# New order of all queues and transfers, with output-projection chunks 1 and 7 split into a rounded part and a remainder

### What does this kernel compute?

```python
def attn(x):                      # a cumulative mix, then a gated unit
    q, k, v = split(rms(x) @ w_qkv.T); q, k = rms(q), rms(k)
    w = exp(k)
    y = sigmoid(q) * (cumsum(w * v) / (cumsum(w) + 1e-6))
    u, g = split(y @ w_swiglu.T)
    return x + u * silu(g) @ w_out.T

def xattn(x, ctx):                # 16 heads, 8 kv heads, of 128
    h = ln(x)
    q, k, v, qx = [fp8(h / scale_m) * scale_m @ w_m.T * w_scale_m for m in ("q", "k", "v", "qx")]
    kx, vx = split(ctx @ w_kv_x.T)
    core = gqa(head_ln(q), head_ln(k), v); xout = gqa(head_ln(qx), head_ln(kx), vx)
    cat = concatenate([core, xout])               # 4096 channels
    return fp8(cat / proj_smooth) @ wproj.T * (proj_in_scale * proj_w_scale)

def ffn(x):                       # top 2 of 8 experts, rank 16 changes to W1 and W2
    ...
    return mix @ W2 + combine.sum(-1) * b2 + l2

x = layernorm(x + attn(x)); x = layernorm(x + xattn(x, ctx)); x = layernorm(x + ffn(x))
```

### What was edited?

The order of the transfers and of every engine's queue is another one. The projection chunks 7 and 1 join `SPLIT`, so that only chunk 0 is multiplied in fp32. More remainders are computed on GpSimd (13 pieces, before 4; of these five, before one, have a scale), fewer on VectorE (25, before 30). VectorE takes over five of the sums of the output rounding and both of GpSimd's in the input rounding, the copy of the transposed context, and two more of the copies of v. `LAST_OF` is written in another form with the same values. In the queues below GpSimd's is whole, TensorE's is cut to a stretch, and the others are left out.

```diff
-CHUNKS = [("qkv", 0), ("qkv", 1), ("ug", 0), ("ug", 1), ("out", 0), ("k", 0), ("vx", 0), ("q", 0), ("k", 1), ("kx", 0), ("ug", 2), ("v",
-    0), ("out", 1), ("q", 1), ("ug", 3), ("q", 2), ("v", 1), ("q", 3), ("proj", 0), ("q", 6), ("q", 4), ("kx", 1), ("proj", 4), ("q",
-    5), ("vx", 1), ("proj", 1), ("q", 7), ("w1", 0), ("w2", 1), ("proj", 2), ("proj", 3), ("w1", 1), ("proj", 5), ("proj", 6), ("a2",
-    0), ("b1", 0), ("proj", 7), ("low", 0), ("w2", 0)]
-SPLIT = [("k", 0), ("q", 0), ("v", 0), ("q", 1), ("k", 1), ("q", 2), ("v", 1), ("q", 3), ("q", 4), ("q", 6), ("q", 7), ("q", 5),
-    ("proj", 2), ("proj", 4), ("proj", 3), ("proj", 5), ("proj", 6)]
-LOWS = {"dve": [("q", 0, 1), ("k", 0, 1), ("q", 0, 0), ("k", 0, 0), ("v", 0, 0), ("v", 0, 1), ("q", 1, 0), ("k", 1, 0), ("k", 1, 1),
-    ("q", 2, 0), ("q", 2, 1), ("q", 3, 1), ("q", 3, 0), ("v", 1, 1), ("v", 1, 0), ("q", 4, 1), ("q", 4, 0), ("q", 7, 0), ("q", 7, 1),
-    ("q", 6, 1), ("q", 6, 0), ("q", 5, 1), ("q", 5, 0), ("proj", 2, 0), ("proj", 3, 0), ("proj", 5, 0), ("proj", 4, 1), ("proj", 4, 0),
-    ("proj", 6, 0), ("proj", 6, 1)], "pool": [("q", 1, 1), ("proj", 2, 1), ("proj", 3, 1), ("proj", 5, 1)]}
+CHUNKS = [("qkv", 0), ("qkv", 1), ("q", 0), ("vx", 0), ("ug", 1), ("kx", 0), ("ug", 0), ("ug", 2), ("out", 0), ("k", 0), ("q", 1), ("k",
+    1), ("ug", 3), ("out", 1), ("q", 2), ("q", 3), ("v", 0), ("v", 1), ("q", 4), ("q", 7), ("q", 5), ("vx", 1), ("proj", 0), ("kx", 1),
+    ("proj", 3), ("proj", 2), ("q", 6), ("w1", 0), ("proj", 1), ("proj", 6), ("w2", 0), ("w1", 1), ("proj", 4), ("b1", 0), ("low", 0),
+    ("proj", 7), ("proj", 5), ("a2", 0), ("w2", 1)]
+SPLIT = [("q", 0), ("q", 1), ("k", 0), ("k", 1), ("q", 2), ("q", 3), ("v", 0), ("v", 1), ("q", 4), ("q", 5), ("q", 6), ("q", 7), ("proj",
+    1), ("proj", 2), ("proj", 3), ("proj", 4), ("proj", 7), ("proj", 6), ("proj", 5)]
+LOWS = {"dve": [("q", 0, 1), ("q", 0, 0), ("q", 1, 1), ("q", 1, 0), ("k", 0, 0), ("k", 1, 0), ("q", 2, 1), ("q", 2, 0), ("k", 0, 1), ("v",
+    0, 1), ("q", 3, 1), ("v", 1, 0), ("v", 1, 1), ("q", 4, 1), ("q", 5, 1), ("q", 5, 0), ("q", 7, 0), ("q", 7, 1), ("proj", 1, 1), ("q",
+    6, 1), ("proj", 2, 1), ("proj", 3, 0), ("proj", 3, 1), ("proj", 4, 1), ("proj", 6, 0)], "pool": [("k", 1, 1), ("q", 3, 0), ("v", 0,
+    0), ("q", 4, 0), ("q", 6, 0), ("proj", 1, 0), ("proj", 2, 0), ("proj", 4, 0), ("proj", 7, 1), ("proj", 5, 1), ("proj", 5, 0), ("proj",
+    6, 1), ("proj", 7, 0)]}
...
-KEPT_V = {"dve": [("vx", 0, 0), ("vx", 0, 1), ("v", 0, 0)], "act": [("vx", 1, 0), ("vx", 1, 1), ("v", 1, 0), ("v", 0, 1), ("v", 1, 1)]}
-CAT_SUMS = {"dve": [4, 7, 8, 9, 10, 12, 13], "pool": [0, 1, 2, 3, 5, 6, 11, 14, 15]}
-FRONT_SUMS = {"dve": [(0, 0), (1, 0)], "pool": [(0, 1), (1, 1)]}
+KEPT_V = {"dve": [("vx", 1, 0), ("v", 0, 0), ("vx", 1, 1), ("v", 0, 1), ("v", 1, 0)], "act": [("vx", 0, 0), ("vx", 0, 1), ("v", 1, 1)]}
+CAT_SUMS = {"dve": [0, 2, 3, 4, 5, 6, 7, 8, 10, 11, 12, 15], "pool": [1, 9, 13, 14]}
+FRONT_SUMS = {"dve": [(0, 0), (0, 1), (1, 0), (1, 1)], "pool": []}
...
-LAST_OF = [UNIT_OF[PHASES - 1, t] for t in range(SEQS)]
+LAST_OF = [max(n for n, (_, s) in enumerate(ORDER) if s == t) for t in range(SEQS)]
...
                 load_weights(sp, 0)
                 load_weights(sp, 1)
                 sp.dma_start(ctx_in[:], a["ctx"]).then_inc(ctx_loaded, 16)
-                load_weights(sp, 2)
-                load_weights(sp, 3)
+                for n in range(2, 8):
+                    load_weights(sp, n)
                 sp.dma_start(vec[:], a["vec"]).then_inc(vec_loaded, 16)
-                load_weights(sp, 4)
-                for n in range(5, len(CHUNKS)):
+                for n in range(8, len(CHUNKS)):
                     load_weights(sp, n)
                 for t in range(SEQS):
                     sp.wait_ge(z_done, t + 1)
...
                 turn_heads(pe, ("kx", 0, 1))
                 gate_up(pe, 10)
+                turn_in(pe, 0)
+                project(pe, ("vx", 0, 1))
                 mix_down(pe, 8)
                 gate_up(pe, 11)
+                gate_up(pe, 12)
                 mix_down(pe, 9)
-                gate_up(pe, 12)
-                mix_down(pe, 10)
                 project(pe, ("q", 0, 0))
-                mix_down(pe, 11)
                 project(pe, ("k", 0, 0))
                 gate_up(pe, 13)
-                turn_heads(pe, ("kx", 0, 0))
+                mix_down(pe, 10)
+                project(pe, ("k", 1, 0))
+                mix_down(pe, 11)
+                gate_up(pe, 14)
+                gate_up(pe, 15)
                 project(pe, ("q", 1, 0))
-                gate_up(pe, 14)
                 mix_down(pe, 12)
-                gate_up(pe, 15)
-                project(pe, ("k", 1, 0))
-                project(pe, ("q", 2, 0))
+                turn_heads(pe, ("q", 0, 0))
                 mix_down(pe, 13)
-                turn_heads(pe, ("k", 0, 0))
-                turn_heads(pe, ("q", 0, 0))
                 mix_down(pe, 14)
                 mix_down(pe, 15)
+                project(pe, ("q", 2, 0))
+                turn_heads(pe, ("k", 0, 0))
+                turn_heads(pe, ("kx", 0, 0))
+                project(pe, ("q", 3, 0))
+                turn_heads(pe, ("q", 1, 0))
+                turn_in(pe, 1)
                 score(pe, 0)
+                project(pe, ("vx", 1, 0))
+                project(pe, ("kx", 1, 0))
+                score(pe, 1)
+                turn_heads(pe, ("k", 1, 0))
+                project(pe, ("q", 0, 1))
+                turn_heads(pe, ("q", 2, 0))
+                project(pe, ("k", 0, 1))
                 project(pe, ("v", 0, 0))
-                turn_heads(pe, ("q", 1, 0))
-                project(pe, ("kx", 1, 0))
-                project(pe, ("q", 3, 0))
-                turn_in(pe, 1)
-                score(pe, 1)
                 turn_probs(pe, 0)
-                project(pe, ("vx", 1, 0))
+                project(pe, ("q", 1, 1))
+                project(pe, ("vx", 1, 1))
+                turn_heads(pe, ("q", 0, 1))
+                turn_heads(pe, ("k", 0, 1))
+                project(pe, ("k", 1, 1))
+                turn_probs(pe, 1)
+                score(pe, 2)
...
                     done = pool.memset(rank[:, e:e + 1], float(EXPERTS - e))
                 done.then_inc(rank_done, 1)
                 mean_x_of(pool)
+                root_x(pool)
                 root_kq(pool, 0, 0)
                 root_kq(pool, 0, 1)
-                root_x(pool)
                 root_kq(pool, 1, 0)
                 root_kq(pool, 1, 1)
                 head_root(pool, ("kx", 0, 1))
-                split_low(pool, ("q", 1), 1)
+                split_low(pool, ("k", 1), 1)
+                mixed_root_of(pool, 0)
                 head_root(pool, ("kx", 0, 0))
-                mixed_root_of(pool, 0)
+                split_low(pool, ("q", 3), 0)
                 head_root(pool, ("q", 0, 0))
-                round_sum(pool, 0, 1)
                 head_root(pool, ("k", 0, 0))
+                head_root(pool, ("k", 1, 0))
                 head_root(pool, ("q", 1, 0))
+                mixed_root_of(pool, 1)
                 head_root(pool, ("q", 2, 0))
-                head_root(pool, ("k", 1, 0))
-                mixed_root_of(pool, 1)
+                head_root(pool, ("q", 3, 0))
+                split_low(pool, ("v", 0), 0)
+                head_root(pool, ("kx", 1, 0))
                 normalise(pool, 0)
-                head_root(pool, ("q", 3, 0))
-                head_root(pool, ("kx", 1, 0))
-                round_sum(pool, 1, 1)
+                head_root(pool, ("q", 0, 1))
+                head_root(pool, ("k", 0, 1))
                 normalise(pool, 1)
-                head_root(pool, ("k", 0, 1))
-                head_root(pool, ("q", 0, 1))
+                split_low(pool, ("q", 4), 0)
                 head_root(pool, ("q", 1, 1))
+                head_root(pool, ("q", 4, 0))
                 head_root(pool, ("k", 1, 1))
                 head_root(pool, ("q", 2, 1))
                 normalise(pool, 2)
-                cat_add(pool, 0)
-                head_root(pool, ("q", 4, 0))
-                cat_add(pool, 1)
+                split_low(pool, ("q", 6), 0)
                 normalise(pool, 3)
                 head_root(pool, ("q", 7, 0))
+                cat_add(pool, 1)
+                head_root(pool, ("q", 3, 1))
                 normalise(pool, 4)
-                head_root(pool, ("q", 3, 1))
                 head_root(pool, ("q", 5, 0))
                 normalise(pool, 5)
-                cat_add(pool, 2)
                 head_root(pool, ("q", 4, 1))
-                split_low(pool, ("proj", 2), 1)
+                split_low(pool, ("proj", 1), 0)
+                split_low(pool, ("proj", 2), 0)
                 normalise(pool, 6)
-                cat_add(pool, 3)
-                head_root(pool, ("q", 5, 1))
                 head_root(pool, ("q", 6, 0))
                 normalise(pool, 7)
```

(220 more changed lines are left out.)

533 lines of the change are left out of this document (228 added, 305 removed), and 11 rows, old and new, of tables (PROJECTED, TURNS).

### What did one profiled run look like?

One profiled execution on the slowest core, in us unless ns is written; L12 is line 12 of the kernel. 1 busy time (PEld: TensorE's weight loads), 2 busy tenths in 40 slices (PEclk: granted clock), 3 DMA queues, 4 the chain that ended last, 5 costly groups with the idle time before them and its releaser, 6 DMA issues.

```text
span 198.4 us, 3794 instructions; the slowest of 8 cores (191.3 to 198.4 us)
## 1 busy us (share of the span) xinstructions
PE 183.0 (92%) x1088; PEld 150.3 (76%) x1088; DVE 149.5 (75%) x437; ACT 128.9 (65%) x380; POOL 93.6 (47%) x129
## 2 busy tenths in 40 slices
PE   5898998999869999999999999999998699999990
PEld 5456768798656757768788789799887589999970
DVE  0009559597488989999999999998998955865573
ACT  3235567489478999999699998888741422444320
POOL 2032025705525673886679779673344503523321
PEclk9999999999969999999999999999999969999997
DMA  6999970134999940000000650082000000000000
GB/s 128 269 309 334 349 259 30 34 116 128 260 330 281 383 169 0 3 0 3 0 0 0 243 186 1 0 297 78 0 3 2 2 0 0 3 0 5 0 26 26
DMA packets 6355, 21.12 MB, mean 106 GB/s; under 512 B 704, under 2 KB 1088, under 8 KB 6336
## 3 DMA queue, kind: packets, MB, share of 16 engines
q1 hardware_dynamic: 6336, 20.89, 32.8%
HBM read 20.62 MB, written 0.26 MB: 105 GB/s over the span
## 4 chain that ended last, share of the span: by engine, by line
PE 48%; POOL 17%; DVE 13%; issue 11%; DMA 7%; ACT 3%; POOLq 0%; SPq 0%; DVEq 0%; ACTq 0%
POOL head_rstd L1336 7%; PE turn L354 6%; PE region L575 5%; PE p_last L625 4%; PE region L547 4%; DMA raw<-in_q 4%; PE region L669 3%; POOL fsum L1354 3%; POOL probs L1348 3%; DMA raw<-in_qkv 3%; PE cum L591 3%; PE region L559 3%; PE cum L607 3%; PE region L511 3%; DVE head_stats L1607 2%
## 5 line engine op out<-in xcount | busy, mean ns | idle before, releaser
L1336 POOL TENSOR_TENSOR head_rstd<-head_rstd,half_neg 128x4 f32<-128x4 f32 x24 | 28.3, 1181 | 2.0
L1075 ACT ACTIVATE probs<-cum,negmax 128x128 f32<-128x128 f32 x64 | 22.8, 383 | 6.0 <-DVE negmax L1653 6.0
L1348 POOL TENSOR_TENSOR probs<-probs,precip 128x512 f32<-128x512 f32 x16 | 17.8, 1113 | 17.1 <-DVE precip L1658 17.1
L1057 ACT ACTIVATE qn<-region,head_shift,head_rstd 128x128 f32<-128x128 f32 x64 | 24.3, 486 | 1.3 <-DVE head_shift L1615 1.3
L1335 POOL TENSOR_SCALAR head_rstd<-head_stats 128x4 f32<-128x4 f32 x24 | 7.0, 292 | 28.6 <-DVE head_stats L1607 28.4
L547 PEld LDWEIGHTS region<-yt,raw 128*128 128x128 f32 x128 | 16.3, 191 | 2.1 <-issue 1.6
L354 PE MATMUL turn<-ident,qn 128*128 128x128 f32 x96 | 14.8, 286 | 2.6 <-ACT qn L1057 2.6
L547 PE MATMUL region<-yt,raw 128*128 128x128 f32 x128 | 16.9, 276 | 0.0
L1370 POOL TENSOR_TENSOR part<-act,weight 128x128 f32<-128x128 f32 x16 | 7.9, 499 | 18.6 <-ACT act L1120 10.2
L354 PEld LDWEIGHTS turn<-ident,qn 128*128 128x128 f32 x96 | 12.0, 147 | 5.1 <-ACT qn L1057 3.3
L1075 ACT ACTIVATION_READ_ACCUMULATOR probs<-cum,negmax 128x1 f32 x64 | 14.2, 222 | 0.0
(11 more groups left out here) (227 smaller groups left out, 528.2 us busy)
## 6 DMA issues: line engine op xcount, KB each, us to landing
raw<-in_q SPq DMA_DIRECT2D x8, 512.0 KB, 9.4
raw<-in_proj SPq DMA_DIRECT2D x8, 512.0 KB, 5.4
raw<-in_ug SPq DMA_DIRECT2D x4, 512.0 KB, 12.8
raw<-in_w SPq DMA_DIRECT2D x4, 512.0 KB, 5.9
raw<-in_out SPq DMA_DIRECT2D x2, 512.0 KB, 14.8
raw<-in_k SPq DMA_DIRECT2D x2, 512.0 KB, 12.9
raw<-in_vx SPq DMA_DIRECT2D x2, 512.0 KB, 12.4
raw<-in_kx SPq DMA_DIRECT2D x2, 512.0 KB, 12.5
```

Source lines behind the costliest of these rows:

```text
L1057: done = act.activation(qn[:, NORM[item] % QN_RING, h, :], heads[:, h, :], ACT.Identity, bias=head_shift[:, n, h:h + 1], scale=head_rstd[: ...
L1075: done = act.activation(probs[:, n % 2, h, :], p_score[:, h, :], ACT.Exp, bias=negmax[:, n % 2, h:h + 1], accum_out=psums[:, n % 2, h:h + 1])
L1336: pool.tensor_tensor(rstd, rstd, half_neg[:, 0:UNIT], ALU.pow).then_inc(rooted, 1)
L1348: pool.tensor_tensor(probs[:, n % 2], probs[:, n % 2], precip[:, n % 2, :].unsqueeze(2).to_broadcast([P, UNIT, P]), ALU.mult).then_inc(p_n ...
```

### How long did it take before?

| what | us |
|---|---|
| time before, median of 3 (lowest, highest) | 210.31 (210.15, 210.62) |
| span of the profiled execution, slowest core (core 7) | 198.4 |
| spans of the other seven cores | 191.3 to 194.6 |
| TensorE busy, core 7 | 183.0 (92%) |
| VectorE busy | 149.5 (75%) |
| ScalarE busy | 128.9 (65%) |
| GpSimd busy | 93.6 (47%) |
| HBM read | 20.62 MB |

### Faster or slower?

Run time went down by 4.0%.

| | before | changed |
|---|---|---|
| time, median of 4 executions each | 210.47 us (210.15 to 210.82) | 201.41 us (200.83 to 203.75) |
| ratio, 95% interval | | 0.9601 (0.9506 to 0.9696) |
| spans of the eight cores, profiled execution | 191.3 to 198.4 us | 196.1 to 199.3 us (its time: 201.16 us) |
| TensorE, VectorE, GpSimd busy, slowest core | 183.0, 149.5, 93.6 us | 178.0, 160.5, 100.2 us |

The recorded time fell by 9.1 us. The spans say the opposite: seven of the eight cores became 3 to 7 us longer in the profiled execution, and only core 7 became shorter, 198.4 to 197.6 us. In each of the four executions of the changed kernel, the time is 1.8 to 1.9 us above the longest span. So a kernel whose longest span is 198.4 us should take about 200 us, not 210.

A forecast was written before the change was run, and what follows sets the result against it. The prediction took TensorE to bound the kernel's middle, loosely, with VectorE and GpSimd close beside it. Splits 3.0 plus transfers 1.5 minus GpSimd's delays 1.2 made 3.3 us less: 207.0 us, range 203.8 to 210.4 us.

The forecast's parts named there:

- 3.3 us less, 207.0 us: Whole kernel: 3.0 us for the splits plus 1.5 us for the transfers minus 1.2 us for GpSimd's added work.
- I count 3.0 us: Output projection: splitting chunks 7 and 1 shortens four TensorE units, 3.1 us, the last by 0.6 more; counted as 3.0.
- what holds VectorE holds TensorE: Between 80 and 124 us on core 7: TensorE, busy 42.95 of 44 us, is held by whatever holds VectorE or GpSimd.
- I count 1.5 us: From 46 us on core 7: q2 and q3 ahead of gate/up weights shrink a 7.35 us transfer wait; 1.5 us gained.
- I charge 1.2 us: GpSimd: some 16 us more work delays head roots and normalisations queued behind it, costing 1.2 us.
- The prediction's own way to slower: Three scaled remainders, 3.9 us each, delay head roots TensorE awaits: 9 us lost, 216 us; slower by over 0.2%: chance 0.20.

### Why was the prediction wrong?

The forecast was 207.0 us, 3.3 us under 210.3, with 203.8 to 210.4 as its range; measured were 201.41 against 210.47 us, a ratio of 0.9601. **The main cause of the measured difference is TensorE's granted clock in the executions of the kernel before, not the work that the change moves.** Run again 63 times, the kernel before took 195.3 to 199.6 us in the 47 executions with all cores near the full clock, and 209.4 to 216.2 us in the 16 in which pairs of its cores had a mean clock of 0.81 to 0.88. The clocks of its first four executions are not on record; by their times, 210.15 to 210.82 us, they go with the 16. With all cores near the full clock the changed kernel is slower: 201.95 against 196.19 us, ratio 1.0269 (1.0216 to 1.0322), and 1.0247 (1.0202 to 1.0291) in a second series. So the forecast had the work of the change wrong by its sign as well, 3.3 us less where 5 us more were measured, and that the recorded time fell, as forecast, was luck.

1. **The base of the sum, "3.3 us less, 207.0 us": the step that failed.** It took the 3.3 us from the 210.31 us of the table, after reading every term from a profile whose longest span is 198.4 us. The changed kernel's executions show a time 1.8 to 1.9 us above the longest span, so that profile belongs to a time near 200 us. The 10 us between are, in executions that do have a record, 15 us on some cores at a clock of 0.85, as in the execution with spans of 208.0, 207.8 and six of 191 to 194 us. Ten microseconds that no view of the profile shows were taken for what the device time always has around the span.
2. **"I count 3.0 us" for the splits: the durations right, the worth wrong.** Split units of chunks 1 to 7 take 0.94 us, and the last unit, which took 3.08 us at a low clock, takes 1.04 us, as forecast or better. But the changed kernel with both splits undone took 201.39 us, with them 201.41 to 202.33 us. Most of the saved 3.1 us of TensorE falls where VectorE sets the pace: between 80 and 124 us VectorE is busy 43.45 of 44 us, and TensorE idles 3.6 to 3.9 us. With the splits undone the attention, from the first unit's row maximum to the sixteenth's, even took 1.8 us less, and only what follows it took 1.2 us more. The prediction had read VectorE at 42.33 of 44 us and said that what holds VectorE holds TensorE, and then gave the full 3.0 us all the same.
3. **"I count 1.5 us" for the earlier transfers: about right for that part alone.** Loading q2 and q3 earlier in the kernel before gave 0.7 to 1.3 us (0.9964 and 0.9933 of its time). In the changed kernel it does not show: the attention's first row maximum starts at 56.9 us on average over 24 cores, in the kernel before at 56.0 us over 16. The chain shows the scale vector landing at 20.35 us and a wait of 6.72 us for v; what each of them costs was not tried.
4. **"I charge 1.2 us" for the remainders on GpSimd: the largest error of a term.** With all 13 remainders on GpSimd cut to one of their 512 columns the changed kernel took 194.28 us and not 201.95, and in a second series 195.81 and not 202.33, so the 13 cost 6.5 to 7.7 us. The charge was for nine more of them, less five sums, so the two are not like for like, but it is too small by some microseconds at least: the change as a whole came out 5 us slower, 3.4 of them inside the attention (88.4 us on every core, before 85.0 on average). GpSimd's own work was not underrated, as its busy time rose by 6.6 us where 16 was forecast, and a remainder took 1.36 to 1.41 us where 1.28 was forecast, a scaling 1.67 where 2.62 was. What the charge left out is VectorE, whose instructions are held up while GpSimd reads. VectorE's busy time rose from 149.9 to 160.7 us with moved work that nearly cancels, and fell to 151.5 us (without three added memsets) when the pieces were cut. The prediction's own way to slower, head roots late by 9 us, had the right culprit and the right sign of the work; VectorE as a victim was missing in it. How much the head roots behind the remainders lose was not separated.

The Trainium skill says in SBUF — State Buffer, Who interferes with whom, that a VectorE instruction with two inputs in SBUF contends with a GpSimd instruction that reads SBUF, and that beside one in a two-port mode whichever is issued first blocks the other fully. The trace agrees: in the changed kernel the median of the step that masks the exponent stays at 295 ns and single ones take up to 1.31 us, and a sum of two inputs (`fsum`) took 1.48 us beside a remainder of 1.27 us on GpSimd, with a mean of 0.42 us before. The row maximum (`negmax`), which reads PSUM, kept its 0.68 to 0.69 us.

By parts, then, with all cores near the full clock: the 13 remainders on GpSimd cost 6.5 to 7.7 us, and with them cut the kernel is about 1% shorter than the kernel before (ratios 0.9887, 0.9827 to 0.9946, and 0.9907, 0.9871 to 0.9944). That is not what the new order wins, because this kernel computes nine fewer remainders in full than the kernel before. What the new order is worth by itself, with the remainders where they were, was not tried. It has a cost of its own: GpSimd's scaling of the probabilities holds VectorE up by 7.1 us in the changed kernel, cut remainders or not, and by 2.7 us in the kernel before, an estimate from single instructions in the timelines.

Open is whether the changed kernel also keeps off the low clock. None of its 16 executions had a core under 0.97; of the kernel before 16 of 63 had one at 0.86 or less, but only 4 of the 34 that were taken beside twelve of the changed kernel. A kernel with TensorE as dense as before, the one with the cut remainders, had 1 of 16, so density in the middle stage is not the whole answer.

### What carries over to other kernels?

Before taking a gain off a measured time, hold that time against the longest span of the profile. If they differ by more than in other executions (here 12 us where 1.8 us is usual), the time and the profile show different conditions, and both have to be read core by core, with the clock. Work moved to GpSimd is not free while VectorE is the fuller engine, even if GpSimd has idle time: look at the longest single instructions of VectorE, not at their median. And a matmul made shorter is worth little in a stretch where TensorE already waits for VectorE.

### What did the runs show of the hardware?

Pairs of cores (0 and 1, 2 and 3, 4 and 5, 6 and 7) fall to the low clock together: 208.0 and 207.8 us at 0.851 beside 191.8 and 192.1 us at 0.998 on the same die. The lowest mean clock was 0.814, and 0.85 was the common one. The cores at 0.85 took 15 us more for a span of 193 us, 8%, though their clock was 15% lower, so by these two numbers TensorE's rate sets somewhat under half of this kernel's time, an estimate.

The Trainium skill's TensorE: Matmul & The Clock Gate, Part 1, tells of a peak-current limiter that takes a die to 13/16 of the full clock, which is 0.8125. The lowest mean here, 0.814, is close to it; but in 11 of the 16 executions two of a die's four cores kept 0.98 or more while the other two fell, where the page has the whole die fall. Here the measurement decides. No profile here was taken in such an execution, so when in the span the clock falls, and by what cause, is not known.

A GpSimd scaling of 512 columns, of which the kernel before has one, took 2.62 us on the core that the forecast was read from and 1.58 to 2.72 us on the 16 cores of two profiles. In the changed kernel the five take 1.67 us on average, with a median of 1.60. So a row of one instruction is a poor price.
